# A decoder kernel on eight cores: another order of loads and of the first stage, and three normalizations by another engine

## The chip, the cores and the metric

One Trainium2 chip, all 8 NeuronCores. Each core runs the same program on 4 of the 32 batches and shares nothing with the others. The time is device microseconds of the slowest core. Engines: TensorE (PE) multiplies, VectorE (DVE), ScalarE (ACT) and GpSimd (POOL) work on elements, SyncE (SP) issues loads; ScalarE can issue loads too.

## The reference, cut to what matters

Six stages, each followed by a residual sum and a normalization without weights, numbered 0 to 5: A linear attention, B cross attention with a mask over all keys that is causal in effect, C a feed-forward with 2 shared and 4 routed experts (top 2), D self-attention with rotary embedding, E cross attention with relative bias and key mask, F a router over 8 experts of which one is evaluated with its weight.

```
layernorm(x) = (x - mean) / sqrt(var + 1e-5)
A: q, k, v = x @ W_qkv + b_qkv;  pq, pk = elu(q) + 1, elu(k) + 1        # 16 heads of 8
   attn = (pq @ (pk.T @ v)) / (pq . sum(pk) + 1e-6)                     # by head
B: softmax(mask(q k.T / sqrt(8))) v @ Wo + bo,  k, v from the context
F: softmax(x @ Wr), x @ W1 -> gelu -> @ W2, times the last expert's weight
```

Sizes: 32 x 64 tokens of 128 features, context 64 x 128 per batch, hidden width 512, all in float32.

## The kernel before

A core has 256 tokens in two tiles (`t` = 0, 1) of 128 partitions. The order on every engine is written out by hand: one function per engine (`block.sync`, `block.tensor`, ...) lists its instructions, and semaphores tie them. An engine takes its instructions strictly in this order, so whatever stands behind a waiting one waits too.

Loads. All weights lie in packs: `pa` (linear attention and masks), `pb` (B, and the key and value weights of E), `pc` (C, D, the rest), `w_ff` (experts). SP issues them in a row; ScalarE issues the first part of `pa`. `bkv` is the bias of keys and values, broadcast to 128 partitions, `row` a table with one filled row for biases that are added by a matmul with `ones`; SP waits for its zeros before it loads that row.

First stage. `lin_project` multiplies x by the key and value weights, VectorE adds `bkv`, ScalarE and VectorE make the features (`lin_features`, `lin_queries`), `lin_state` the product of keys and values, masked to heads by VectorE (`state`), `lin_out` the result with its sums. `project_context` makes keys and values of the context, for B and for E. `keep_busy` is a matmul on zeros whose result nobody reads. Keys of B and D are used masked: `k_heads` holds one copy per head of a half (`half_mask`), made by ScalarE and GpSimd.

Normalization `n`: VectorE takes statistics (`collect`), the variance and adds epsilon (`variance`), GpSimd raises it to -1/2 (`deviation`), VectorE applies it (`normalize`), TensorE transposes the result (`turn_x`), ScalarE copies the transpose to SBUF (`take_xT`). Attention layers share `attention_body` on all engines. In F the router's softmax is one GpSimd power over both tiles (`exponentiate_gate`), and its steps are `gate_step` on VectorE.

## Time and profile before

| | |
|---|---|
| median of 3 runs | 102.54 us (102.48 to 102.87) |
| profiled execution | 103.53 us |
| its span on the slowest core (core 0) | 101.5 us |
| spans of the cores | 97.3 to 101.5 us |
| busy on core 0: PE, DVE, ACT, POOL | 85.1, 48.5, 47.4, 25.9 us |
| moved by DMA | 6.46 MB in 2734 packets |

The span runs from a core's first to its last instruction; the execution's time has launch and end around it. Busy times overlap between engines, so they don't add up to the span; what sets the end is read from the chain of waits.

### The profile page before, as it was taken

The page shows a single profiled execution, that of the slowest core. Times are in us where ns is not written, and L with a number is a line of the kernel's source. Part 1 is how long each engine was busy: PE and PEld are TensorE (multiplying, and loading weights), DVE is VectorE, ACT ScalarE, POOL GpSimd, SP SyncE. Part 2 cuts the span into 40 slices and gives each one's busy share as a digit, 9 for nine tenths or more (in the row PEclk, how much of TensorE's full clock was granted, in tenths as well). Part 3 has the DMA queues.
Part 4 walks back from the last instruction along what each step waited for, and adds up shares of the span by engine and source line. Part 5 has one row for each costly group of instructions (what it writes and reads, how often), then busy time and mean ns, then how long its engine had stood idle before and what let it go on. Part 6 is the DMA issues. An engine that isn't in the chain of part 4 may idle for free.

```text
span 101.5 us, 1926 instructions; the slowest of 8 cores (97.3 to 101.5 us)
## 1 busy us (share of the span) xinstructions
PE 85.1 (84%) x733; PEld 61.0 (60%) x733; DVE 48.5 (48%) x161; ACT 47.4 (47%) x113; POOL 25.9 (26%) x39
## 2 busy tenths in 40 slices
PE   6792389499799999999999989959999979979700
PEld 2260266134588789999999967138855348737600
DVE  0205607819925439410122539997341794441271
ACT  5004109833781685675555025868422358355200
POOL 7201047440002200063000044993030000034630
PEclk9999999999999999999999999999999999999985
DMA  1989999998300000000000000000000000000001
GB/s 20 142 107 285 304 323 338 329 269 217 123 0 0 6 0 0 3 6 0 0 0 0 0 0 0 6 0 0 0 0 0 6 0 0 0 0 0 6 0 52
DMA packets 2734, 6.46 MB, mean 64 GB/s; under 512 B 291, under 2 KB 1445, under 8 KB 2726
## 3 DMA queue, kind: packets, MB, share of 16 engines
q1 hardware_dynamic: 2582, 6.14, 22.4%
q10 hardware_dynamic: 144, 0.20, 0.6%
q8 instruction: 6, 0.10, 0.4%
q14 instruction: 2, 0.02, 0.1%
HBM read 6.21 MB, written 0.13 MB: 62 GB/s over the span
## 4 chain that ended last, share of the span: by engine, by line
PE 52%; DVE 21%; DMA 10%; POOL 5%; ACT 4%; issue 3%; SPq 2%; POOLq 1%
PE ps_s L527 10%; DMA pb<-in_pack_b 10%; PE ps_m L434 7%; PE ps_s L547 5%; DVE shifted L897 4%; DVE row_max L890 4%; PE ps_t L425 4%; PE ps_m L547 4%; POOL g_exp L1069 3%; PE ps_s L357 3%; DVE qkT L885 2%; PE ps_s L291 2%; POOL rstd L1052 2%; DVE x_new L874 2%; PE ps_s L411 2%
## 5 line engine op out<-in xcount | busy, mean ns | idle before, releaser
L1052 POOL TENSOR_TENSOR rstd<-var_eps,minus_half 128x1 f32<-128x1 f32 x12 | 6.6, 553 | 45.2 <-DVE var_eps L855 30.7
L750 ACT ACTIVATE shifted<-ps_s,pc 128x256 f32<-128x256 f32 x28 | 13.0, 474 | 8.7 <-PE ps_s L527 8.7
L527 PE MATMUL ps_s<-xT,w_ff 128*128 128x256 f32 x56 | 15.9, 384 | 0.0
L291 PE MATMUL ps_s<-nothing 128*128 128x512 bf16 x27 | 9.6, 455 | 0.9 <-POOL nothing L1105 0.9
L890 DVE TENSOR_REDUCE row_max<-ps_s 128x8 f32<-128x512 f32 x12 | 8.0, 684 | 4.8 <-PE ps_s L411 4.7
L425 PE MATMUL ps_t<-pa,probs 128*128 128x128 f32 x48 | 7.3, 285 | 2.2 <-ACT probs L695 2.2
L695 ACT ACTIVATE probs<-shifted 128x512 f32<-128x512 f32 x12 | 7.3, 631 | 4.0 <-DVE shifted L897 4.0
L527 PEld LDWEIGHTS ps_s<-xT,w_ff 128*128 128x128 f32 x56 | 8.8, 191 | 0.5 <-ACT shifted L750 0.3
L425 PEld LDWEIGHTS ps_t<-pa,probs 128*128 128x128 f32 x48 | 5.0, 140 | 6.1 <-ACT probs L695 4.0
L897 DVE TENSOR_TENSOR shifted<-ps_s,row_max 128x512 f32<-128x512 f32 x12 | 8.0, 686 | 0.2
L547 PEld LDWEIGHTS ps_s<-w_ff,shifted 128*128 128x128 f32 x48 | 7.2, 191 | 0.6
L700 ACT COPY probsT<-ps_t 128x512 f32<-128x512 f32 x12 | 6.7, 584 | 1.5 <-PE ps_t L425 1.3
L547 PE MATMUL ps_s<-w_ff,shifted 128*128 128x128 f32 x48 | 7.3, 274 | 0.0
L411 PE MATMUL ps_s<-k_heads_B,qT 64*64 64x512 f32 x32 | 6.0, 608 | 0.0
L547 PEld LDWEIGHTS ps_m<-w_ff,shifted 128*128 128x128 f32 x32 | 4.8, 191 | 0.4
L1102 POOL TENSOR_TENSOR rel_lo<-probs,rel_hi 128x512 fp32r<-128x512 f32 x2 | 2.5, 1269 | 9.6 <-ACT rel_hi L670 9.6
L291 PEld LDWEIGHTS ps_s<-nothing 128*128 128x128 bf16 x27 | 3.0, 117 | 3.1 <-issue 1.4
L547 PE MATMUL ps_m<-w_ff,shifted 128*128 128x128 f32 x32 | 4.9, 274 | 0.0
L842 DVE RECIPROCAL den_inv<-ps_m 128x16 f32<-128x16 f32 x6 | 1.5, 258 | 6.5 <-PE ps_m L434 6.5
L969 DVE SCALAR_TENSOR_TENSOR y_C<-ps_m,g_weights,y_C 128x128 f32<-128x128 f32 x4 | 1.2, 346 | 5.9 <-PE ps_m L547 5.9
L547 PEld LDWEIGHTS ps_t<-w_ff,shifted 128*128 128x128 f32 x32 | 3.9, 192 | 0.1
L547 PE MATMUL ps_t<-w_ff,shifted 128*128 128x128 f32 x32 | 3.9, 275 | 0.0
(165 smaller groups left out, 154.7 us busy)
## 6 DMA issues: line engine op xcount, KB each, us to landing
w_ff<-in_w_experts SPq DMA_DIRECT2D x7, 512.0 KB, 13.4
pc<-in_pack_c SPq DMA_DIRECT2D x1, 605.0 KB, 11.9
...
pa<-in_pack_a ACTq DMA_DIRECT2D x1, 192.5 KB, 3.9
pa<-in_pack_a SPq DMA_DIRECT2D x1, 140.0 KB, 7.7
xT<-in_xT SPq DMA_DIRECT2D x1, 128.0 KB, 3.7
bkv<-in_bkv_lin SPq DMA_DIRECT2D x1, 128.0 KB, 7.3
```

What stands on the lines that cost most here:

```text
L291: pe.matmul(bank_[:], nothing[:].broadcast_to([P, P]), nothing[:].broadcast_to([P, 512]), start=True, stop=True)
L411: mm = pe.matmul(ps_s[t][half][batch(b), :], q[rows_, batch(b)], k_heads[lay.name][rows_, t * BT + b, :, :], start=False, stop=True, skip_ ...
L425: mm = pe.transpose(ps_t[half][:, i * P:(i + 1) * P], probs[:, t, first:first + 2, :], ident)
L434: mm = pe.matmul(ps_m[t][batch(b), i * 2 * HV:(i + 1) * 2 * HV], probsT[:, t, i, batch(b)], v_heads[lay.name][:, t * BT + b, i, :], start= ...
L527: pe.matmul(h_bank[j % 3][:, 0:N], w1(e, j % FB), xT[:, 1 + 3 * f, :], start=True, stop=True)\
L547: mm = pe.matmul(acc_bank[group][t][:, t * D:(t + 1) * D], h[:, k % RING, tok(t)], w2(e, j % FB), start=first and (t == 0 or group == NE), ...
L695: act.activation(probs[:, t, some, :], shifted[:, t, some, :], ACT.Exp, scale=HD**-0.5 if lay is not LAYER_E else 1.0).then_inc(s_exp, 1)
L700: act.copy(probsT[:, t, half * PAIRS:(half + 1) * PAIRS, :], ps_t[half][:])\
L750: act.activation(h[:, k % RING, :], h_bank[j % 3][:, 0:N], ACT.Relu if f == 0 else ACT.Gelu, bias=bias[:, j:j + 1]).then_inc(s_h, 1)
L890: dve.tensor_reduce(row_max[:, t, half * HH:(half + 1) * HH], ps_s[t][half][:].rearrange("p (h k) -> p h k", k=S), AX.X, ALU.max).then_inc ...
L897: dve.tensor_tensor(shifted[:, t, some, :], ps_s[t][half][:].rearrange("p (h k) -> p h k", k=S), row_max[:, t, some].unsqueeze(2).broadcas ...
L1052: pool.tensor_tensor(rstd[:, t, :], var_eps[:, t, :], minus_half[:], ALU.pow).then_inc(s_rstd, 1)
```

## The change

Loads: `bkv` is gone; its numbers stand in `row`, which is cleared second on GpSimd and loaded second on SP. The first part of `pa` holds only key and value weights, the query weight is in the second. `pb` comes in two loads, with what B's keys and values need in the first, and `x_in` between them.

First stage: the bias goes into PSUM by a matmul ahead of the product, keys and values lie in different banks, ScalarE reads the keys from PSUM, VectorE copies the values. The masked state is one multiply for each batch. `lin_out` goes ahead of the context. The first keys are masked 2 heads by ScalarE, 3 by VectorE, 3 by GpSimd (before: 4 and 4). ScalarE copies the context's values later.

Normalizations 1, 2, 3: the logarithm of variance plus epsilon and the exponential of -1/2 of it, both on ScalarE. Normalization 1 is applied to tile 0 before tile 1's statistics. Normalization 5 and the router go tile by tile, and ScalarE issues the second output.

```diff
+BY_LOG = (1, 2, 3)
+KEYS_B_ACT, KEYS_B_DVE, KEYS_B_POOL = range(0, 2), range(2, 5), slice(5, 8)
...
-    ("wkv_lin", 2 * D), ("wq_lin", D), ("bq_lin", 1), ("block_mask", D), ("head_mask", H), ("half_mask", HH),
+    ("wkv_lin", 2 * D), ("wq_lin", D), ("bq_lin", 1), ("block_mask", H * HV), ("half_mask", HH),
     ("ident", P)])
-FIRST_A = PACK_A["bq_lin"].stop
+FIRST_A = PACK_A["wkv_lin"].stop
 PACK_B, WIDTH_B = _columns([
-    ("B_wk", D), ("E_wk", D), ("B_wv", D), ("E_wv", D), ("B_bk", 1),
+    ("B_wk", D), ("B_wv", D), ("B_bk", 1), ("E_wk", D), ("E_wv", D),
...
+FIRST_B = PACK_B["B_bk"].stop
+ROWS, WIDTH_ROWS = _columns([("ones", P), ("bkv_lin", 2 * D), ("C_gate_bias", NE),
...
             sp.dma_start(xT_0[:], xT_in).then_inc(s_xT_in, 16)
-            sp.dma_start(bkv[:], bkv_lin.broadcast_to([P, 2 * D])).then_inc(s_bkv, 16)
+            sp.wait_ge(s_row_zero, 1)
+            sp.dma_start(row[0:1, :], rows).then_inc(s_rows, 16)
             sp.dma_start(pa[:, FIRST_A:], pack_a[:, FIRST_A:]).then_inc(s_pa, 16)
             sp.dma_start(ctxT[:], ctxT_in).then_inc(s_ctx_in, 16)
-            sp.dma_start(pb[:], pack_b).then_inc(s_pb, 16)
+            sp.dma_start(pb[:, 0:FIRST_B], pack_b[:, 0:FIRST_B]).then_inc(s_pb_first, 16)
             sp.dma_start(x_in[:], x.rearrange("(t p) d -> p t d", p=P)).then_inc(s_x_in, 16)
+            sp.dma_start(pb[:, FIRST_B:], pack_b[:, FIRST_B:]).then_inc(s_pb, 16)
             sp.dma_start(mask_in[:], key_mask).then_inc(s_mask_in, 16)
-            sp.wait_ge(s_zeros, 4)
-            sp.dma_start(row[0:1, :], rows).then_inc(s_rows, 16)
...
-            for t in range(T):
-                sp.wait_ge(s_x, normed(5, t))
-                sp.dma_start(out[t * P:(t + 1) * P, :], x_new[:, 5, t, :]).then_inc(s_out, 16)
+            sp.wait_ge(s_x, normed(5, 0))
+            sp.dma_start(out[0:P, :], x_new[:, 5, 0, :]).then_inc(s_out, 16)
...
+                pe.wait_ge(s_rows, 16)
+                for t in range(T):
+                    pe.matmul(ps_t[t][:, 0:D], ones, R("bkv_lin")[:, 0:D], start=True, stop=False)
+                for t in range(T):
+                    pe.matmul(ps_s[1][0][:, t * D:(t + 1) * D], ones, R("bkv_lin")[:, D:], start=t == 0, stop=False,
+                              skip_group_check=True)
                 pe.wait_ge(s_pa_first, 16)
                 pe.wait_ge(s_xT_in, 16)
                 for t in range(T):
-                    pe.matmul(ps_t[t][:, 0:2 * D], xT_0[:, tok(t)], A("wkv_lin"), start=True, stop=True)\
+                    pe.matmul(ps_t[t][:, 0:D], xT_0[:, tok(t)], A("wkv_lin")[:, 0:D], start=False, stop=True)\
                         .then_inc(s_lin_kv, 1)
+                for t in range(T):
+                    mm = pe.matmul(ps_s[1][0][:, t * D:(t + 1) * D], xT_0[:, tok(t)], A("wkv_lin")[:, D:], start=False,
+                                   stop=True, skip_group_check=True)
+                mm.then_inc(s_lin_kv, 1)
+                pe.wait_ge(s_pa, 16)
                 pe.matmul(ps_m[0][:, 0:N], A("wq_lin"), xT_0[:], start=True, stop=True).then_inc(s_lin_q, 1)
-                keep_busy(ps_s[1][1], 1)
...
+                pe.wait_ge(s_pb_first if n == "B" else s_pb, 16)
...
             for t in range(T):
                 lin_state(t)
+            keep_busy(ps_s[1][1], 3)
+            for t in range(T):
+                lin_out(t)
             project_context(0, "B")
-            for t in range(T):
-                lin_out(t)
             project_context(1, "E")
-            keep_busy(ps_s[0][0], 5)
+            keep_busy(ps_s[0][0], 2)
             pe.wait_ge(s_const, 1)
             turn_x(0, 0)
             masks(LAYER_B, 0)
             project(LAYER_B, 0)
             turn_x(0, 1)
 
-            pe.wait_ge(s_vBE, 2 * T)
-            pe.wait_ge(s_kT, 2)
-            masks(LAYER_B, 1)
             scores(LAYER_B, 0, 0)
             project(LAYER_B, 1)
             scores(LAYER_B, 0, 1)
-            for half in range(HALVES):
-                scores(LAYER_B, 1, half)
+
+            pe.wait_ge(s_vBE, 1)
+            mask(LAYER_B, 1, 0)
+            scores(LAYER_B, 1, 0)
+            pe.wait_ge(s_vBE, 2)
+            pe.wait_ge(s_kT, 2)
+            mask(LAYER_B, 1, 1)
+            scores(LAYER_B, 1, 1)
...
-            keep_busy(ps_s[0][0], 5)
+            keep_busy(ps_s[0][0], 1)
+            gate(1, 0)
+            keep_busy(ps_s[0][0], 1)
             turn_x(4, 1)
-            for t in range(T):
-                gate(1, t)
+            gate(1, 1)
...
             def take_context():
                 act.wait_ge(s_context_mm, 1)
                 act.activation(kT["B"][:], ps_s[1][0][:, N:2 * N], ACT.Identity, bias=W("B_bk")).then_inc(s_kT, 1)
-                act.wait_ge(s_zeros, 3)
-                for t in range(T):
-                    take_values("B", ps_s[1][0][:, t * BT * S:(t + 1) * BT * S], t, s_vBE)
-
                 act.wait_ge(s_pa, 16)
                 act.wait_ge(s_kT, 1)
-                for i in range(HH // 2):
+                for i in KEYS_B_ACT:
                     last = act.activation(k_heads["B"][:, :, i, :], kT["B"][:].rearrange("p (b s) -> p b s", b=BC),
                                           ACT.Copy, scale=A("half_mask")[:, i:i + 1])
                 last.then_inc(s_kh["B"], 1)
+
+            def take_values_B():
+                act.wait_ge(s_zeros, 3)
+                take_values("B", ps_s[1][0], 0, BC, s_vBE)
+
+            def take_context_E():
                 act.wait_ge(s_context_mm, 2)
-                for t in range(T):
-                    take_values("E", ps_s[1][1][:, t * BT * S:(t + 1) * BT * S], t, s_vBE)
+                take_values("E", ps_s[1][1], 0, BC, s_vBE)
...
+            def deviation(n, t):
+
+                act.wait_ge(s_eps, 1)
+                act.wait_ge(s_mean, normed(n, t))
+                act.activation(log_var[:, t, :], mean_var[:, t, 1:2], ACT.Ln, bias=eps[:]).then_inc(s_log, 1)
+                act.wait_ge(s_log, (n - BY_LOG[0]) * T + t + 1)
+                act.activation(rstd[:, t, :], log_var[:, t, :], ACT.Exp, scale=-0.5).then_inc(s_rstd, 1)
...
-                    act.activation(warm[:, 0:1], warm[:, 1:2], ACT.Gelu)
+                    act.preload_act_table_set("gelu_and_others")
+                else:
+                    deviation(lay.norm + 1, 0)
+                    deviation(lay.norm + 1, 1)
...
+            act.preload_act_table_set("natural_log_exp_and_others")
...
             feed_forward(0)
+            for t in range(T):
+                deviation(2, t)
...
+            act.wait_ge(s_x, normed(5, 1))
+            act.dma_start(out[P:2 * P, :], x_new[:, 5, 1, :]).then_inc(s_out, 16)
...
-                dve.wait_ge(s_bkv, 16)
-                for t in range(T):
-                    dve.wait_ge(s_lin_kv, t + 1)
-                    dve.tensor_tensor(kv_ones[:, t, 0:2 * D], ps_t[t][:, 0:2 * D], bkv[:], ALU.add)\
-                        .then_inc(s_lin_biased, 1)
+                dve.wait_ge(s_lin_kv, T + 1)
+                dve.tensor_copy(v_ones[:, :, :, 0:HD],
+                                ps_s[1][0][:, 0:T * D].rearrange("p (t h m) -> p t h m", t=T, h=H))\
+                    .then_inc(s_v_lin, 1)
...
+            def mask_keys_B(some):
+
+                dve.wait_ge(s_kT, 1)
+                for i in some:
+                    last = dve.tensor_scalar(k_heads["B"][:, :, i, :], kT["B"][:].rearrange("p (b s) -> p b s", b=BC),
+                                             A("half_mask")[:, i:i + 1], None, ALU.mult)
+                if i == KEYS_B_DVE[-1]:
+                    last.then_inc(s_kh["B"], 1)
...
-                if lay is LAYER_D:
+                if lay is not LAYER_E:
...
+            def router_shift(t):
+
+                logits = ps_m[t][:, t * NR:(t + 1) * NR]
+                dve.wait_ge(s_gate_mm, T + t + 1)
+                dve.tensor_reduce(g_max[:, t:t + 1], logits, AX.X, ALU.max).then_inc(s_gate, 1)
+                dve.wait_ge(s_gate, GATE_STEPS + 2 * t + 1)
+                dve.tensor_scalar(g_shifted[:, t, :], logits, g_max[:, t:t + 1], None, ALU.subtract).then_inc(s_gate, 1)
+
+            def router_weight(t):
+
+                first = GATE_STEPS + 2 * T + 3 * t
...
+                for t in range(T):
+                    router_shift(t)
+                for t in range(T):
+                    router_weight(t)
...
-                both_statistics(5, [y_F[:, t, :] for t in range(T)])
+                    dve.wait_ge(s_sum_F[t], 2)
+                    collect(5, t, y_F[:, t, :])
+                    variance(5, t)
...
-            for t in range(T):
-                normalize(0, t, y_A[:, t, :])
+            mask_keys_B(KEYS_B_DVE[0:1])
+            normalize(0, 0, y_A[:, 0, :])
+            normalize(0, 1, y_A[:, 1, :])
+            mask_keys_B(KEYS_B_DVE[1:])
...
                 pool.wait_ge(s_pa, 16)
                 pool.tensor_copy(id16[:], ident)
+                pool.tensor_copy(ident_r[:], ident)
                 pool.wait_ge(s_pb, 16)
                 pool.tensor_copy(causal[:], W("causal")).then_inc(s_const, 1)
-                pool.tensor_copy(ident_r[:], ident)
+                for t in range(T):
+                    deviation(0, t)
+                pool.wait_ge(s_kT, 1)
+                mask_keys("B", KEYS_B_POOL)
...
+                for t in range(T):
+                    pool.wait_ge(s_gate, GATE_STEPS + 2 * (t + 1))
+                    pool.tensor_tensor(g_exp[:, t, :], base_e[:, t, :], g_shifted[:, t, :], ALU.pow)\
+                        .then_inc(s_gate_exp, 1)
...
+            pool.memset(row[:], 0.0).then_inc(s_row_zero, 1)
...
             for n in "BED":
                 pool.memset(v_heads[n][:], 0.0).then_inc(s_zeros, 1)
-            pool.memset(row[:], 0.0).then_inc(s_zeros, 1)
             make_constants()
-            pool.wait_ge(s_kT, 1)
-            mask_keys("B", slice(HH // 2, HH))
-            for t in range(T):
-                deviation(0, t)
             add_output_bias(LAYER_B)
-            for t in range(T):
-                deviation(1, t)
             split_relative_bias()
-            for t in range(T):
-                deviation(2, t)
             for t in range(T):
                 mask_turned_keys(t)
             add_output_bias(LAYER_D)
             mask_keys("E", slice(0, HH))
-            for t in range(T):
-                deviation(3, t)
             for t in range(T):
                 deviation(4, t)
             exponentiate_gate()
```

Three places show it in the order of instructions. TensorE at the start, before (`row` is the table of biases, `nothing` the zeros of `keep_busy`):

```order
L291 MATMUL ps_s<-nothing 128x512 x7
L301 MATMUL ps_t<-pa,xT 128x256 x2
L303 MATMUL ps_m<-xT,pa 128x256
L291 MATMUL ps_s<-nothing 128x512
L311 MATMUL ps_s<-kv_ones,phi_k 128x129 x2
L311 MATMUL ps_t<-kv_ones,phi_k 128x129 x2
L326 MATMUL ps_s<-ctxT,pb 128x256
L329 MATMUL ps_s<-pb,ctxT 64x64 x8
L318 MATMUL ps_m<-state,phi_q 64x144 x4
L326 MATMUL ps_s<-ctxT,pb 128x256
L329 MATMUL ps_s<-pb,ctxT 64x64 x8
L291 MATMUL ps_s<-nothing 128x512 x5
```

and now:

```order
L301 MATMUL ps_t<-row 128x128 x2
L303 MATMUL ps_s<-row 128x128 x2
L308 MATMUL ps_t<-pa,xT 128x128 x2
L311 MATMUL ps_s<-pa,xT 128x128 x2
L315 MATMUL ps_m<-xT,pa 128x256
L324 MATMUL ps_s<-v_ones,phi_k 128x144 x2
L324 MATMUL ps_t<-v_ones,phi_k 128x144 x2
L292 MATMUL ps_s<-nothing 128x512 x3
L332 MATMUL ps_m<-state,phi_q 64x144 x4
L340 MATMUL ps_s<-ctxT,pb 128x256
L343 MATMUL ps_s<-pb,ctxT 64x64 x8
L340 MATMUL ps_s<-ctxT,pb 128x256
```

Bias products stand ahead of the projection, the products with `state` ahead of both contexts. Three `keep_busy` stand where one stood, in another place; behind the last row shown there are 2 for 5.

GpSimd up to the first biases of the output, before:

```order
L1057 CAST id<-pa 128x128
L1059 CAST causal<-pb 128x64
L1060 CAST ident_r<-pa 128x128
L1062 ISA
L1062 TENSOR_SCALAR key_neg<-mask_in 2x128
L1064 CAST select<-pb 2x128
L1084 TENSOR_TENSOR k_heads_B<-kT_B,pa 128x4x256
L1052 TENSOR_TENSOR rstd<-var_eps,minus_half 128x1 x2
L1078 TENSOR_SCALAR xT_bias<-xT,pb 128x128 x2
```

and now:

```order
L1123 CAST id<-pa 128x128
L1124 CAST ident_r<-pa 128x128
L1126 CAST causal<-pb 128x64
L1118 ISA
L1118 TENSOR_TENSOR rstd<-var_eps,minus_half 128x1 x2
L1156 TENSOR_TENSOR k_heads_B<-kT_B,pa 128x4x192
L1132 TENSOR_SCALAR key_neg<-mask_in 2x128
L1134 CAST select<-pb 2x128
L1150 TENSOR_SCALAR xT_bias<-xT,pb 128x128 x2
```

The two powers (`rstd`) moved ahead of the key masks, `key_neg` and `select` behind them, and both still stand behind `causal`, which needs the last part of `pb`.

VectorE between the first variances and layer B, before:

```order
L855 TENSOR_SCALAR var_eps<-mean_var 128x1
L874 TENSOR_SCALAR x_new<-y_A,mean_var,rstd 128x128 x2
L890 TENSOR_REDUCE row_max<-ps_s 128x8
L897 TENSOR_TENSOR shifted<-ps_s,row_max 128x512
L890 TENSOR_REDUCE row_max<-ps_s 128x8
```

and now:

```order
L886 BN_AGGR mean_var<-stats 128x2
L890 TENSOR_SCALAR var_eps<-mean_var 128x1
L915 TENSOR_SCALAR k_heads_B<-kT_B,pa 128x4x64
L908 TENSOR_SCALAR x_new<-y_A,mean_var,rstd 128x128 x2
L915 TENSOR_SCALAR k_heads_B<-kT_B,pa 128x4x64 x2
L933 TENSOR_REDUCE row_max<-ps_s 128x8
L940 TENSOR_TENSOR shifted<-ps_s,row_max 128x512
```

One key mask stands ahead of the two `x_new`, two behind them.

## Rows read from the trace of the kernel before

**Rows 1.** The page, the chain that ended last by engine.

```profile
PE 52%; DVE 21%; DMA 10%; POOL 5%; ACT 4%; issue 3%; SPq 2%; POOLq 1%
```

**Rows 2.** The cores: span and mean granted TensorE clock.

```profile
core 0: 101.5 us, clock 0.984
core 1: 97.3 us, clock 0.982
```

**Rows 3.** The chain of waits, core 0: start, us, what.

```profile
2.58 10.35 DMA pb<-in_pack_b
```

**Rows 4.** The chain of waits, core 1.

```profile
2.57 7.15 DMA pb<-in_pack_b
```

**Rows 5.** The DMA issues of core 0: queue, KB, us to landing.

```profile
pa<-in_pack_a ACTq DMA_DIRECT2D x1, 192.5 KB, 3.9
pa<-in_pack_a SPq DMA_DIRECT2D x1, 140.0 KB, 7.7
...
bkv<-in_bkv_lin SPq DMA_DIRECT2D x1, 128.0 KB, 7.3
ctxT<-in_ctxT SPq DMA_DIRECT2D x1, 128.0 KB, 7.9
x_in<-in_x SPq DMA_DIRECT2D x1, 128.0 KB, 11.0
```

**Rows 6.** Stretches of core 0: busy by engine, PEclk, DMA share, GB/s.

```profile
2.00:4.00 2.00, 2.00 (x5) 0.46 (x3) 0.51 (x6) 0.63 (x2) 1.09 (x2) 1.00 1.59 206
4.00:6.00 2.00, 1.37 (x4) 1.14 (x4) 0.00 (x0) 0.00 (x0) 0.00 (x0) 1.00 0.39 30
6.00:8.00 2.00, 2.00 (x5) 0.85 (x4) 0.00 (x0) 0.00 (x0) 0.00 (x0) 1.00 0.84 149
20.00:36.00 16.00, 15.29 (x193) 10.41 (x193) 8.50 (x21) 8.45 (x19) 2.42 (x5) 1.00 0.36 103
```

**Rows 7.** Timeline of core 0, first scores: start, us, engine, line, operation.

```profile
4.68 2.07 PE L301 MATMUL ps_t<-pa,xT 128*128 128x256 f32 x4 [0.63 <-DMA pa<-in_pack_a]
...
13.06 1.19 PE L326 MATMUL ps_s<-ctxT,pb 128*128 128x256 f32 x2 [1.90 <-DMA pb<-in_pack_b]
...
15.83 0.17 DVE L819 TENSOR_SCALAR den<-ps_m 128x16 f32<-128x16 f32 x1 [3.43 <-PE ps_m L318]
15.91 1.92 POOL L1084 TENSOR_TENSOR k_heads_B<-kT_B,pa 128x1024 f32<-128x1024 f32 x1 [1.76 <-ACT kT_B L645]
...
16.79 1.18 DVE L835 TENSOR_TENSOR y_A<-heads,x_in 128x128 f32<-128x128 f32 x1
...
18.93 1.16 POOL L1052 TENSOR_TENSOR rstd<-var_eps,minus_half 128x1 f32<-128x1 f32 x2 [1.10 <-DVE var_eps L855]
...
20.00 0.30 PE L348 MATMUL ps_m<-pa,x_new 128*128 128x128 f32 x1 [1.29 <-DVE x_new L874]
...
21.61 1.08 PE L411 MATMUL ps_s<-k_heads_B,qT 64*64 64x512 f32 x4
```

**Rows 8.** Timeline of core 1, TensorE, the same stage.

```profile
9.86 0.67 PE L326 MATMUL ps_s<-ctxT,pb 128*128 128x256 f32 x2 [1.37 <-DMA pb<-in_pack_b]
```

**Rows 9.** Small operations, timeline of core 0.

```profile
34.03 1.06 ACT L664 COPY probs<-ps_s 128x512 f32<-128x512 f32 x1
...
37.08 0.20 ACT L740 ACTIVATE g_exp<-g_shifted 128x8 f32<-128x8 f32 x1
...
58.41 1.07 POOL L1052 TENSOR_TENSOR rstd<-var_eps,minus_half 128x1 f32<-128x1 f32 x2 [11.97 <-DVE var_eps L870]
```

**Rows 10.** The groups of instructions, ScalarE on 256 columns.

```profile
L750 ACT ACTIVATE shifted<-ps_s,pc 128x256 f32<-128x256 f32 x28 | 13.0, 474 | 8.7 <-PE ps_s L527 8.7
```

**Rows 11.** Timeline of core 0, the end.

```profile
92.64 2.91 POOL L1069 TENSOR_TENSOR g_exp<-base_e,g_shifted 128x16 f32<-128x16 f32 x1 [2.14 <-DVE g_shifted L939]
...
96.73 0.60 DVE L1000 SCALAR_TENSOR_TENSOR y_F<-ps_t,g_probs,y_F 128x128 f32<-128x128 f32 x2
...
99.18 0.35 DVE L874 TENSOR_SCALAR x_new<-y_F,mean_var,rstd 128x128 f32<-128x128 f32 x1 [0.17 <-POOL rstd L1052]
```

123 lines of the change are left out of this document (62 added, 61 removed).

## The prediction

> **What bounds the kernel now.** I read the cores first, then the chain of waits, then the stage in which the chain sits on a load. The eight cores run the same program and differ: core 0 needs 101.5 us and core 1 97.3 [rows 2]. The chain of core 0 begins with the load of `pb`, issued at 2.58 and landed 10.35 us later, at 12.93; on core 1 the same load lands at 9.72 [rows 3, 4]. From that landing to the end core 0 takes 88.6 us and core 1 87.6, so nearly all of the difference between cores is when `pb` lands. On the whole chain TensorE has 52%, VectorE 21%, DMA 10% [rows 1]. So two things can be won: the time before the first scores, and small waits of a serial program after them.
>
> In core 0's start the landings are (issue plus median): first part of `pa` 4.62, `bkv` 8.47, second part of `pa` 9.34, `ctxT` 10.00, `pb` 12.93, `x_in` 14.05 [rows 5]. Between 4 and 6 us the DMA engines are 39% busy and move 30 GB/s, against 206 before and 149 after [rows 6]. That lull sits where `bkv`, one row of 1 KB fetched 128 times, is the next to land.
>
> TensorE waits for `pb` until 13.06, does one key and value projection of the context, and only then the products of the linear attention, whose sums VectorE reads from 15.83. At 16.79 one addition of two SBUF operands takes 1.18 us, beside a GpSimd multiply that runs from 15.91 to 17.83. The first power of GpSimd comes at 18.93, the first transpose at 20.00, the first scores at 21.61 [rows 7].
>
> **The change: the start.** (a) Loads. `bkv` goes. Its place cost 8.47 - 4.62 = 3.85 us, where another load of 128 KB (`ctxT`) cost 10.00 - 9.34 = 0.66 [rows 5]; so I take 3.2 us off the last landing of the set, 14.05, which is now that of the rest of `pb`: 10.9. New is that SP waits for a GpSimd memset before its second issue. That memset is wider, and second on GpSimd, so I expect it at about 1.7, and the following issues some 0.5 us later than now. I take 11.5 for `pb`, with 10.9 and 14.0 (nothing saved) as ends. Its small first part stands ahead of `x_in`, and lands at about 8 to 9.
>
> (b) Projection. The four matmuls of the bias row and the four that follow have twice the columns of today's two, which took 2.07 us [rows 7]: at that rate 4.1 us, at the rate of core 1 (0.67 for a 256-column product against 1.19 on core 0 [rows 7, 8]) about 2.3. I take 3.0, from 4.3 (when the row should land) to 7.3; the query product ends at 8.3. It waits for the second part of `pa` too, which I expect before 7.5. From there two activations (under 0.47 each [rows 10]: 0.9), one VectorE operation (0.4), the first product of the linear attention (0.5) put the reading of the sums at 10.1 instead of 15.83. Ends: 9.3 and 11.6. The addition on VectorE and the wait for `bkv` are gone; the copy of the values takes the place of the first and lies beside ScalarE's exponentials. The merged state multiplies (4 for 8) save some 0.3 us on VectorE, in front of the last product only.
>
> (c) From the sums to the first transpose it is 20.00 - 15.83 = 4.17 us now. The stalled addition falls back to the 0.27 of an unhindered one, since GpSimd masks after its powers: 4.17 - 0.9 = 3.3. One key mask of VectorE stands ahead of the first normalization: +0.3, so 3.6, and 13.7. TensorE has two contexts and two fills to do in that time: at core 1's rate (0.67 for the keys [rows 8], about as much for the values) 0.3 + 2.6 + 0.5 = 3.4, so it is ready at 13.5; the second context needs all of `pb`, 11.5 + 1.3 + 0.5 = 13.3. Three ends within 0.4 us: I take 13.8. What was hidden behind the load of `pb` is now all close to the path.
>
> (d) First scores now follow the transpose by 1.61 us. The masks: GpSimd's three heads cost 3/4 of 1.92, 1.44 us [rows 7], and can't start before its second power ends, at about 13.6; so 15.1. VectorE does two more masks behind its second normalization, 0.5 us. If they must wait until GpSimd is done: 15.6. I take the first scores at 15.8 instead of 21.61: **-5.8**.
> The Trainium skill (SBUF — State Buffer, Who interferes with whom) says that VectorE and GpSimd share a port pair as a lock, which a VectorE instruction takes when it has two SBUF inputs, and also a `tensor_scalar` or copy whose source and target are both in SBUF. The addition of 1.18 us shows the first kind; no row here shows the second, to which the new masks and the first normalizations belong. By the page the two masks wait; otherwise the scores come at 15.4. The result differs by 0.4 us.
>
> **The change: after the start.** (e) Layer B. The two mask products of tile 1 move behind the first scores, into a stretch where VectorE's reductions set the pace. But ScalarE now takes the values and E's keys there, and the last scores wait for it: three steps of 256 columns, near 0.47 each [rows 10], ending near the first exponential. +0.2, ends 0 and +0.6.
>
> (f) Norms 1, 2, 3. GpSimd's two powers take 1.07 us [rows 9] and have a small VectorE addition before each; instead there are two ScalarE activations of about 0.20 each (the exponential of 8 numbers [rows 9]). Per tile 0.35 less. A logarithm is not in the trace; bounds for a pair are 0.4 and 0.9, from no gain to half a microsecond. Norm 2 stands bare on the path: -0.3. Norm 3 lies beside TensorE, which is full of mask products: 0. In norm 1 the second tile's pair stands ahead of the copy of xT on ScalarE, whose queue then holds a copy of 1.06 us [rows 9] and the second xT: what is won is lost again, 0, ends -0.3 and +0.3.
>
> (g) The end. GpSimd's power of 16 columns takes 2.91 us, its power of one column half of 1.07 [rows 9, 11]. A line through these gives about 1.65 for 8 columns; ends 0.55 and 2.91. The first half starts at about 91.4 rather than 92.64, the second follows: 94.7 rather than 95.55. The statistics of tile 0 go ahead of tile 1's last sum, so that a power of 0.55 lies beside VectorE. From the exponential's end to tile 0's last sum it is 96.73 - 95.55 = 1.18 now, with two bias sums in it; with one it is 0.9: 95.6. Sum, statistics, aggregate and addition of tile 0 take 1.1 (96.7), those of tile 1 1.0 (97.7), its power 0.65 (98.35), its normalization 0.35: 98.7 rather than 99.53 [rows 11]: **-0.8**. TensorE's last product is ready at 95.7, so even a free exponential gives at most -1.1; two of 2.91 would give +1.7. The second output goes out by ScalarE's queue, which waits for nothing else: 0.
>
> **The sum.** -5.8 + 0.2 - 0.3 - 0.8 = -6.7 us against the profiled span of 101.5: 94.8. That execution took 103.53 in all, the median of the runs shown is 102.54. Taking the difference over: **95.8 us**. On a core where `pb` lands early the gain is only some 2 us; but the slowest core sets the time, and the three ends under (c) leave the cores closer together.
>
> **Rivals.** R1, slow TensorE. The same 256-column product takes 1.19 us on core 0 and 0.67 on core 1 [rows 7, 8], though the granted clock stands at 1.00 in every stretch I read [rows 6]; TensorE had idled ahead of both. With fewer fills (3 and 2 for 1 and 5) the stage under (c) could run at the slow rate. The two contexts then take 2.2 us each (1.8 times 1.3, rounded down) instead of 1.3, and the product before them 0.3 more: +2.0, 97.8. Against it: the new order leaves TensorE hardly a gap over 0.6 us.
> R2, the lock hits the wrong instruction. If the keys' projection comes late, VectorE's first mask with it, GpSimd's 1.44 us of masks start before the first normalization, which has an SBUF source and would wait behind it: +1.4, 97.2. For it: 16.79 [rows 7]. Against: the powers stand ahead of the masks.
> R3, the loads are not lighter. If the lull of 4 to 6 us belongs to the start of any load and not to `bkv`, the rest of `pb` lands at 14.0: the transpose comes at 15.8, 2.0 us later: 97.8. For it: core 1's landing is early with the same list.
> R4, slower than before. TensorE stays at the slow rate from the contexts until the first feed-forward. Its 15.3 us of work between 20 and 36 us [rows 6] at 1.8 times would be 12 us more; if over 4.7 us of that falls on the chain beside R1's 2.0, the whole gain is gone. With half of it on the chain: 95.8 + 2.0 + 6.1 = 103.9.
> R5, it does not do what it says: the logarithm costs a table load each time. The built order has one load at the start and one ahead of the Gelu, as now; I leave it under one in a hundred.
>
> **From cases to numbers.** Forecast 0.56 (own range 94.6 to 96.9), R1 0.15, R2 0.10, R3 0.15, R4 0.03, R5 and others 0.01. The range of 8 in 10 takes in R1 to R3 and the better ends of (b) and (g): 94.2 to 98.7. Faster by over 0.5% (what a measurement of this kernel can tell) 0.95, within 0.5% 0.02, slower 0.03.
>
> **What would show it.** In the profile after: `pb` whole at 11 to 12 on the slowest core, no stretch at 30 GB/s, and cores within some 2 us; VectorE's first read of sums at 10.1; its addition of `x_in` back at 0.27; context products at 0.7, not 1.2 (R1); the first normalization right after the first power, the later key masks stretched over 0.5 us beside GpSimd's mask (the lock; R2 if it is the normalization); first scores near 15.8; pairs of ScalarE activations of 0.2 in three norms; two exponentials of some 1.65 us. The forecast is wrong if the first scores come after 17, or if the stretch from there to the end is not 79 us, give or take 0.7, against 79.9 now.

## The result

The changed kernel is faster: over the compared executions its time is 0.9505 of the kernel before, with a 95% interval of 0.9417 to 0.9592. The profiled execution took 97.43 us, another one 97.99, against 102.48 to 103.33 before. The median over its executions is 100.75, because in three of five one or two cores ran 6 to 8 us longer at a lower clock, which the comparison leaves out, while none of the 27 executions of the kernel before that stand beside the experiments took over 103.55 us.

The prediction was 95.8 us, in a range of 94.2 to 98.7. The range held the time, the value was 1.6 us low. Its sum gave -6.7 us, the trace shows -6.1: a start that won a little more than foreseen, and a loss in layer B five times as large.

### The profile page after: what moved, and what is told of

It reads as the page before. It is cut to its first block, busy times and chain, and to the rows that moved or that the text cites. A ratio compares the mean times of both kernels' runs of the same rounds, so it can differ in the third digit from the quotient of the medians.

```text
span 95.4 us, 1942 instructions; the slowest of 8 cores (94.7 to 95.4 us)
## 1 busy us (share of the span) xinstructions
PE 84.8 (89%) x741; PEld 60.9 (64%) x741; DVE 49.5 (52%) x158; ACT 48.1 (50%) x117; POOL 22.9 (24%) x34
## 4 chain that ended last, share of the span: by engine, by line
PE 64%; DVE 20%; POOL 6%; ACT 4%; issue 3%; POOLq 1%; ACTq 0%
PE ps_s L541 11%; PE ps_m L448 7%; PE ps_s L292 6%; PE ps_s L561 6%; PE ps_s L425 5%; PE ps_t L439 4%; PE ps_m L561 4%; POOL g_exp L1140 3%; DVE x_new L908 3%; DVE shifted L940 3%; PE ps_s L371 3%; DVE row_max L933 3%; DVE qkT L928 3%; PE ps_s L355 2%; POOL rstd L1118 2%
## 5 line engine op out<-in xcount | busy, mean ns | idle before, releaser
L292 PE MATMUL ps_s<-nothing 128*128 128x512 bf16 x23 | 8.6, 456 | 0.9 <-POOL nothing L1177 0.9
L1118 POOL TENSOR_TENSOR rstd<-var_eps,minus_half 128x1 f32<-128x1 f32 x6 | 3.4, 568 | 23.7 <-DVE var_eps L890 23.7
L425 PE MATMUL ps_s<-k_heads_B,qT 64*64 64x512 f32 x32 | 7.3, 610 | 0.3 <-DVE k_heads_B L915 0.3
L1165 POOL TENSOR_TENSOR k_heads_D<-qkT,pa 128x512 f32<-128x512 f32 x2 | 2.1, 1046 | 15.9 <-DVE qkT L928 15.9
L908 DVE TENSOR_SCALAR x_new<-ps_t,mean_var,rstd 128x128 f32<-128x128 f32 x6 | 2.4, 408 | 3.4 <-ACT rstd L698 2.7
L292 PEld LDWEIGHTS ps_s<-nothing 128*128 128x128 bf16 x23 | 2.5, 121 | 2.6 <-issue 1.4
## 6 DMA issues: line engine op xcount, KB each, us to landing
pc<-in_pack_c SPq DMA_DIRECT2D x1, 605.0 KB, 10.3
```

Of the source, the lines that this page charges most:

```text
L292: pe.matmul(bank_[:], nothing[:].broadcast_to([P, P]), nothing[:].broadcast_to([P, 512]), start=True, stop=True)
L425: mm = pe.matmul(ps_s[t][half][batch(b), :], q[rows_, batch(b)], k_heads[lay.name][rows_, t * BT + b, :, :], start=False, stop=True, skip_ ...
L1118: pool.tensor_tensor(rstd[:, t, :], var_eps[:, t, :], minus_half[:], ALU.pow).then_inc(s_rstd, 1)
```

## The profile after

First the chain by engine, from the page. DMA had 10% of it [rows 1] and is gone; TensorE has 64% for 52%.

```profile
PE 64%; DVE 20%; POOL 6%; ACT 4%; issue 3%; POOLq 1%; ACTq 0%
```

The cores, span and mean granted clock, which lay between 97.3 and 101.5 us [rows 2], now lie within 0.7 us:

```profile
core 0: 95.3 us, clock 0.982
core 6: 94.7 us, clock 0.995
core 7: 95.4 us, clock 0.998
```

The DMA issues of core 7, the slowest (queue, KB, us to landing), and the stretch from 4 to 6 us (length, then busy time of PE, PEld, DVE, ACT, POOL, granted clock, DMA share, GB/s). They answer to [rows 5, 6]:

```profile
pb<-in_pack_b SPq DMA_DIRECT2D x1, 449.5 KB, 6.8
pa<-in_pack_a SPq DMA_DIRECT2D x1, 204.5 KB, 4.9
pb<-in_pack_b SPq DMA_DIRECT2D x1, 128.5 KB, 5.1
```

```profile
4.00:6.00 2.00, 2.00 (x11) 2.00 (x11) 0.17 (x2) 0.00 (x0) 0.00 (x0) 1.00 0.77 190
```

190 GB/s stand where there were 30. The rest of `pb`, issued at 3.80, lands at 10.6; its first part, issued at 2.82, at 7.9.

The timeline of core 7 up to the first scores (start, us, engine, line, operation), against [rows 7]:

```profile
9.91 0.17 DVE L852 TENSOR_SCALAR den<-ps_m 128x16 f32<-128x16 f32 x1 [0.22 <-PE ps_m L332]
...
10.81 0.29 DVE L868 TENSOR_TENSOR y_A<-heads,x_in 128x128 f32<-128x128 f32 x1
...
12.76 0.34 DVE L908 TENSOR_SCALAR x_new<-y_A,mean_var,rstd 128x128 f32<-128x128 f32 x1
...
13.23 1.48 POOL L1156 TENSOR_TENSOR k_heads_B<-kT_B,pa 128x768 f32<-128x768 f32 x1
13.24 0.30 PE L362 MATMUL ps_m<-pa,x_new 128*128 128x128 f32 x1
...
13.29 1.50 DVE L908 TENSOR_SCALAR x_new<-y_A,mean_var,rstd 128x128 f32<-128x128 f32 x1 [0.19 <-POOL rstd L1118]
...
14.71 0.64 DVE L915 TENSOR_SCALAR k_heads_B<-kT_B,pa 128x256 f32<-128x256 f32 x2
...
15.50 1.08 PE L425 MATMUL ps_s<-k_heads_B,qT 64*64 64x512 f32 x4 [0.33 <-DVE k_heads_B L915]
```

The sums are read at 9.91 instead of 15.83, the addition of `x_in` is back at 0.29 us from 1.18, and the first scores start at 15.50 instead of 21.61. One row is out of line: the second normalization takes 1.50 us where the first takes 0.34, and it ends with GpSimd's mask.

Behind the first scores, TensorE on the same core:

```profile
16.92 1.07 PE L425 MATMUL ps_s<-k_heads_B,qT 64*64 64x512 f32 x4
...
17.93 0.39 PE L374 MATMUL ps_s<-causal,id 128*128 128x512 bf16 x1
...
18.25 1.08 PE L425 MATMUL ps_s<-k_heads_B,qT 64*64 64x512 f32 x4
...
19.26 0.39 PE L374 MATMUL ps_s<-causal,id 128*128 128x512 bf16 x1
...
19.58 1.07 PE L425 MATMUL ps_s<-k_heads_B,qT 64*64 64x512 f32 x4
```

The same stage before, on core 0:

```profile
23.04 1.93 PE L411 MATMUL ps_s<-k_heads_B,qT 64*64 64x512 f32 x12
24.91 0.66 PE L425 MATMUL ps_t<-pa,probs 128*128 128x128 f32 x4
```

From the second score product to the first transpose of probabilities (20.58) TensorE now works without a gap, 3.66 us, where it was 23.04 to 24.91 on core 0 before, 1.87 us. The difference is 1.79 us, and the stage grew by 1.05: before, TensorE waited for the second probabilities (0.52 us idle at 26.30), and now it comes late enough to find them ready.

Since every core runs the same program, times measured from its own first scores agree to 0.04 us between cores (where the clock holds), and are the best measure of the later stages. In us from the first scores, core 0 before and core 7 after, with the change of each stage between two marks:

| Mark | before | after | change of the stage |
|---|---|---|---|
| first scores themselves, from the span's start | 21.61 | 15.50 | -6.11 |
| first product on transposed probabilities, layer B | 5.49 | 6.54 | +1.05 |
| first product of feed-forward C | 14.32 | 15.20 | -0.17 |
| first transpose of norm 2 | 37.79 | 38.48 | -0.19 |
| first product of feed-forward F | 70.32 | 71.06 | +0.05 |
| end of the last normalization | 77.92 | 77.90 | -0.76 |

The sum is -6.1 us, the difference of the spans (101.5 and 95.4). The end on core 7, against [rows 11]:

```profile
86.05 3.26 POOL L1140 TENSOR_TENSOR g_exp<-base_e,g_shifted 128x8 f32<-128x8 f32 x2 [0.93 <-DVE g_shifted L1005]
...
90.26 0.34 DVE L1062 SCALAR_TENSOR_TENSOR y_F<-ps_t,g_probs,y_F 128x128 f32<-128x128 f32 x1
...
93.05 0.35 DVE L908 TENSOR_SCALAR x_new<-y_F,mean_var,rstd 128x128 f32<-128x128 f32 x1 [0.45 <-POOL rstd L1118]
```

Two powers of 8 columns take 3.26 us, 1.63 each, and the first is ready 1.6 us before the second.

## Experiments

Each kernel is compared with the kernel before, run beside it. The changed kernel is called "after" here.

### Layer B: where did 1.05 us come from?

**Late masks in the kernel before** (one part of the change alone):

```diff
-            pe.wait_ge(s_vBE, 2 * T)
-            pe.wait_ge(s_kT, 2)
-            masks(LAYER_B, 1)
             scores(LAYER_B, 0, 0)
             project(LAYER_B, 1)
             scores(LAYER_B, 0, 1)
+            pe.wait_ge(s_vBE, 2 * T)
+            pe.wait_ge(s_kT, 2)
             for half in range(HALVES):
+                mask(LAYER_B, 1, half)
                 scores(LAYER_B, 1, half)
```

> The kernel before, with one part of the change alone: the two mask products of tile 1 in layer B stand among the scores, one ahead of each score product of tile 1, as in the changed kernel. ScalarE's order is that of before, so nothing is late for the masks. Theory 1 (the order on TensorE): the three score products of 128x512 that run in 1.93 us side by side take about 1.07 us each once a mask product stands between them, so the first product on the probabilities' transpose (attend) comes 6.5 us after the first scores instead of 5.5, and the time rises by about 1.0 us (0.6 to 1.2), to 103.5. Rival: what was lost in layer B after the change is ScalarE's wait for the keys of E; then this kernel stays at 5.5 us and within 0.3 us of before.

Measured: 1.0129 of the time before (1.0048 to 1.0209), some 1.3 us. TensorE on core 0:

```profile
22.42 1.08 PE L411 MATMUL ps_s<-k_heads_B,qT 64*64 64x512 f32 x4
23.43 0.39 PE L360 MATMUL ps_s<-causal,id 128*128 128x512 bf16 x1
23.75 1.07 PE L411 MATMUL ps_s<-k_heads_B,qT 64*64 64x512 f32 x4
24.75 0.39 PE L360 MATMUL ps_s<-causal,id 128*128 128x512 bf16 x1
25.07 1.08 PE L411 MATMUL ps_s<-k_heads_B,qT 64*64 64x512 f32 x4
```

All eight cores reach the mark of layer B at 6.54 instead of 5.48 or 5.49. ScalarE's order is the old one, so the rival is out: the place of the masks on TensorE makes the whole 1.05 us.

**The two masks side by side** in after, the two scores of tile 1 behind them:

```diff
             mask(LAYER_B, 1, 0)
-            scores(LAYER_B, 1, 0)
...
             mask(LAYER_B, 1, 1)
+            scores(LAYER_B, 1, 0)
             scores(LAYER_B, 1, 1)
```

> The changed kernel, with the two mask products of tile 1 next to each other, and the two score products of tile 1 behind them next to each other. The second mask still waits for ScalarE's copy of the keys of E (end 18.46). Theory 1: the two score products run in about 1.3 us together instead of 2.4 with the mask between them; the masks end near 18.9, the scores near 20.2 instead of 20.6, and the time falls by 0.3 us (0.1 to 0.5), the wait for ScalarE taking the rest of the 1.05 us. Rival (only the wait for ScalarE counts, not the neighbours): scores end at 20.6 and the time is the same.

Measured: 0.9494 (0.9449 to 0.9539), by time no different from after. The trace tells it apart, core 0:

```profile
17.48 0.39 PE L374 MATMUL ps_s<-causal,id 128*128 128x512 bf16 x1
...
18.16 0.38 PE L374 MATMUL ps_s<-causal,id 128*128 128x512 bf16 x1 [0.29 <-ACT kT_E L679]
18.47 1.09 PE L425 MATMUL ps_s<-k_heads_B,qT 64*64 64x512 f32 x8
19.49 0.66 PE L439 MATMUL ps_t<-pa,probs 128*128 128x128 f32 x4
```

Eight matmuls take 1.09 us, as long as four alone: the two halves, on rows 0 to 63 and 64 to 127 of the array, run at the same time. That it is the rows, and not the equal shape alone, shows in one product by itself: its four matmuls have one shape and one half of the rows, and they start in two pairs 0.48 us apart (16.47 and 16.95). The mark comes at 5.90 instead of 6.54, and 0.38 us of the gain are still there at feed-forward C (14.82 for 15.20). The second mask does wait for ScalarE, 0.29 us. In the profiled execution the slowest core (3) had its clock at 1.2 GHz from about 18 to 21 us and reached the mark at 7.16, which hid the gain.

**The other order of halves** in the kernel before, 1, 1, 0 for 1, 0, 1 (VectorE's maxima wait for both):

```diff
-            for half in range(HALVES):
+            for half in (1, 0):
                 scores(LAYER_B, 1, half)
```

> The kernel before, with the two score products of tile 1 in layer B in the opposite order, so that the three adjacent ones use the halves of the rows in the order 1, 1, 0 instead of 1, 0, 1. Theory 1a: they run side by side because neighbours use different halves of TensorE's rows; then the three take about 2.4 us instead of 1.93. Rival 1b: it is enough that neighbours have the same shape (64x64 weights), with no 128x128 product between them to wait for; then they take 1.93 us as before.

Measured: 102.74 us in a single execution, and the three products take 1.93 us on cores 0 and 6, as before. My expectation was wrong, not the theory: in both orders one half of the rows has two products to do, and the time is that of two, so this experiment tells nothing apart. What does is the pair above, two products on different rows in the time of one, while matmuls of one product on the same rows stand 0.48 us apart.

**Contexts in other banks**, so that all four masks stand ahead of the scores again, in the time in which TensorE waits:

```diff
-                pe.matmul(ps_s[1][i][:, N:2 * N], W(f"{n}_wk"), ctxT[:], start=True, stop=True)
+                pe.matmul(ps_t[i][:, N:2 * N], W(f"{n}_wk"), ctxT[:], start=True, stop=True)
...
             turn_x(0, 1)
+            masks(LAYER_B, 1)
...
```

> The changed kernel, with the keys and values of the contexts projected into the two banks that the transposes use later, so that all four mask products stand ahead of the first scores while TensorE waits for the second normalization, and the score products of (0,1), (1,0) and (1,1) stand side by side. Theory 1: these three take 1.9 to 2.0 us again, and attend comes 5.5 us after the first scores instead of 6.54, the time falls by 1.0 us to about 96.4. Rival: ScalarE's copies of E (end 18.46) then hold the first transposes of the probabilities, and only 0.4 to 0.6 us are won.

Measured: 0.9499 (0.9428 to 0.9571). The mark is at 5.48 or 5.49 on all cores, and feed-forward C at 14.14 on all but one: the whole 1.05 us are back, and ScalarE holds nothing up. The time fell less (best 97.29). In the profiled execution, of 99.09 us, core 2 ended its last normalization 79.36 us after its first scores, where most cores did so after 76.8: it lost 2.5 us by its clock.

### The start

**The broadcast back in after**, second in SyncE's queue; nothing waits for it:

```diff
             sp.dma_start(xT_0[:], xT_in).then_inc(s_xT_in, 16)
+            sp.dma_start(bkv[:], rows[:, ROWS["bkv_lin"]].broadcast_to([P, 2 * D])).then_inc(s_bkv, 16)
```

> The changed kernel, with the broadcast load put back: one row of 1 KB fetched 128 times, second in SyncE's queue; nothing waits for it. Theory 3 (it was this load that made the others late): a stretch of some 2 us at 30 GB/s appears between 4 and 6 us, the rest of pb lands at 12.5 to 13.9 instead of 10.6, and the time rises by 1.5 to 3 us. Rival (the lull belonged to something else, such as the order of the large loads, or the row's own queue place): the landings move by 0.7 us at most, for one more issue and 128 KB, and the time rises by less than 0.7 us.

Measured: 1.0297 (1.0211 to 1.0383), slower than before. Core 5, with the latest start: the issues and the stretch of 4 to 6 us:

```profile
pb<-in_pack_b SPq DMA_DIRECT2D x1, 449.5 KB, 8.7
...
bkv<-in_rows SPq DMA_DIRECT2D x1, 128.0 KB, 6.0
```

```profile
4.00:6.00 2.00, 0.05 (x1) 0.00 (x0) 0.17 (x2) 0.00 (x0) 0.00 (x0) 1.00 0.46 50
```

The lull is back, 50 GB/s where this core moved 184 in after, and the rest of `pb`, issued at 3.88, lands at 12.6. The small row, on which TensorE's first product now waits, comes late too: TensorE starts on it at 7.39, and not at 3.91. The first scores of core 5 come at 19.97, 4.5 us later than the slowest of after, more than I expected. The rest of the loss is of another kind: cores 0 and 4 had their first scores early, at 17.43 and 16.55, and yet were slowest, with 104.6 and 103.8 us; more on that below.

**The kernel before without the broadcast** (it leaves the bias out: VectorE waits for the second part of `pa` and adds columns of `pa` in its place):

```diff
-            sp.dma_start(bkv[:], bkv_lin.broadcast_to([P, 2 * D])).then_inc(s_bkv, 16)
...
```

> The kernel before, with one load alone left out: the broadcast of the bias row. VectorE adds columns that are already there (of pa) in its place, so the bias itself is left out of the computation. Theory 3: without it the lull of 30 GB/s is gone, and pb lands some 3 us earlier on the slowest core, at 9 to 10 instead of 12.93; the first scores come 2.5 to 3.5 us earlier on the slowest core, and the time falls by 2.5 to 3.5 us, about half of what the whole change brought at the start. Rival (the place in the queue of pb and x_in, the smaller pa and the row made the start faster): pb lands 0.7 us earlier at most. A second rival: pb lands earlier, but TensorE's slow clock in that stage (1.19 us for a product of 256 columns) takes part of it back, and the time falls by 1 to 2 us.

Measured: 0.9719 (0.9637 to 0.9801). On core 2, the slowest:

```profile
pb<-in_pack_b SPq DMA_DIRECT2D x1, 578.0 KB, 7.7
```

Issued at 2.10, `pb` lands at 9.8 instead of 12.93 [rows 3]; the slowest core's first scores come at 17.56 instead of 21.61. So of the 6.11 us, 4.05 belong to this one load if the two profiled executions are compared. The one of before was a late one: in the late masks and the other order of halves, whose start is the same, the slowest core's first scores come at 20.99 and 20.94, which leaves 3.4 us for the load; the time itself fell by 2.8%, 2.9 us. The load's cost differs by core: `pb` takes 7.2 to 10.3 us from issue to landing over the eight cores with it, and 6.5 to 7.7 without. Why some cores pay 3 us and others next to nothing stays open.

**And the first context behind the linear attention**, on top of it:

```diff
-            project_context(0, "B")
             for t in range(T):
                 lin_out(t)
+            project_context(0, "B")
```

> The kernel before without the broadcast (so without the bias), and with one more edit: the first context projection, which waits for pb, stands behind the products of the linear attention instead of ahead of them. Theory 7: what the start gained beyond the lighter loads (first scores 17.56 on the slowest core without the broadcast, 15.50 in the changed kernel) is that the sums of the linear attention no longer stand behind pb. The sums are then read at 9 instead of 11.75 on the slowest core, VectorE waits for x_in until about 10.3, and the first scores come at 15.3 to 15.8, 1.8 to 2.2 us earlier than without the broadcast alone; as layer B keeps its old order, the time is 97.0 to 98.5. Rival: the gain was in the key masks and powers (a new order on GpSimd and VectorE), which this kernel doesn't have; then the first scores stay above 16.8.

Measured: 0.9952 (0.9915 to 0.9988), worse than without this edit. The theory fails, and the rival is right in part. On core 0:

```profile
8.72 0.17 DVE L818 TENSOR_SCALAR den<-ps_m 128x16 f32<-128x16 f32 x1
...
11.14 1.91 POOL L1083 TENSOR_TENSOR k_heads_B<-kT_B,pa 128x1024 f32<-128x1024 f32 x1 [0.68 <-ACT kT_B L644]
...
13.01 1.07 POOL L1051 TENSOR_TENSOR rstd<-var_eps,minus_half 128x1 f32<-128x1 f32 x2
13.59 0.35 DVE L873 TENSOR_SCALAR x_new<-y_A,mean_var,rstd 128x128 f32<-128x128 f32 x1 [2.10 <-POOL rstd L1051]
...
13.82 1.13 ACT L638 COPY v_heads_E<-ps_s 64x128 f32<-64x128 f32 x4
...
14.08 0.30 PE L347 MATMUL ps_m<-pa,x_new 128*128 128x128 f32 x1 [1.11 <-DVE x_new L873]
...
15.24 0.27 ACT L673 COPY xT<-ps_m 128x128 f32<-128x128 f32 x1
```

The sums are there by 8.05 to 10.47 on the eight cores, but GpSimd masks keys for 1.91 us before it comes to the powers, and the first scores stay at 16.0 to 18.2. From sums to first scores it is 7.8 us here on core 0, for 5.78 in the kernel before and 5.59 in after. The 2.0 us more than before have two parts. The transpose comes 5.36 us after the sums instead of 4.17, 1.2 us, by the powers behind the mask. From it to the first scores it is 2.45 us instead of 1.61, 0.8 us, since ScalarE still copies E's values and keys (from 13.82) before it copies `xT` at 15.24; the change moved these copies as well. So early sums alone win next to nothing at the first scores: on core 0 the sums are 2.05 us earlier than without this edit (8.72 for 10.77), the scores 0.26 (16.53 for 16.79). What the powers first or the copies later are worth by themselves, with late sums or early ones, was not run.

TensorE idles 1.11 us ahead of the transpose. Cores 2 and 7 then run part of layer B at half clock, reach feed-forward C 17.7 and 17.9 us after their first scores instead of 14.3, and set the time.

**No key mask on GpSimd** in after, three on ScalarE and five on VectorE:

```diff
-KEYS_B_ACT, KEYS_B_DVE, KEYS_B_POOL = range(0, 2), range(2, 5), slice(5, 8)
+KEYS_B_ACT, KEYS_B_DVE = range(0, 3), range(3, 8)
...
```

> The changed kernel, with GpSimd's three key masks taken over by ScalarE (one more, three in all) and VectorE (two more, five in all). Theory 2 (the lock): the second normalization took 1.50 us because GpSimd's mask of 1.48 us ran beside it; without that mask it takes 0.34 us, its transpose comes at 13.8 instead of 14.84, and the first scores come when VectorE's four last masks are done, at 14.9 to 15.1 instead of 15.50 on the slowest core; the time falls by 0.5 us (0.3 to 0.9 if layer B's later wait for ScalarE shortens too). Rival: the 1.50 us are VectorE's own (for instance a wait for the power), and the time rises by 0.6 us, for two more masks on VectorE.

Measured: 0.9498 (0.9447 to 0.9549). Core 0:

```profile
13.14 0.30 PE L362 MATMUL ps_m<-pa,x_new 128*128 128x128 f32 x1
13.18 0.43 DVE L908 TENSOR_SCALAR x_new<-y_A,mean_var,rstd 128x128 f32<-128x128 f32 x1 [0.19 <-POOL rstd L1118]
...
14.96 0.65 PE L425 MATMUL ps_s<-k_heads_B,qT 64*64 64x512 f32 x2 [0.57 <-DVE k_heads_B L915]
```

The normalization takes 0.43 instead of 1.50 us, and the scores follow the first transpose by 1.82 instead of 2.26 us. The stall was GpSimd's doing, and cost 0.44 us of start, not the 1.16 us by which the instruction was longer: VectorE's added masks and the queries end close behind. The time shows nothing of it; the spans of the eight cores, 94.2 to 96.0, are spread wider than the gain.

### After the start

**Norms 1 to 3 on GpSimd again** in after, with GpSimd's powers and VectorE's additions back in their lists:

```diff
-BY_LOG = (1, 2, 3)
+BY_LOG = ()
...
```

> The changed kernel, with the powers of norms 1, 2 and 3 back on GpSimd (and VectorE's small addition ahead of each), in the order of before. Theory 4: the pairs on ScalarE won 0.18 us in norm 1 (from attend to the first feed-forward 8.65 us against 8.83 in the kernel before with late masks) and 0.19 us in norm 2 (23.28 against 23.47 from there to the transpose), nothing in norm 3; so here the last normalization comes 0.35 us later after the first scores than in the changed kernel, 78.2 instead of 77.9 where the clock holds. Rival (my prediction): norm 1 gives 0, norm 2 0.3. Second rival: the difference belongs to something else in these stages, and the stages don't move.

Measured: 0.9585 (0.9543 to 0.9628). Feed-forward C starts 0.29 later (15.49 for 15.20), norm 2 costs 0.19 more (23.47 for 23.28 us from there to its transpose), norm 3 nothing; together 0.48 us at the last normalization (78.36). The pair on ScalarE, norm 2 of core 7 in after:

```profile
53.01 0.30 ACT L696 ACTIVATE log_var<-mean_var,eps 128x1 f32<-128x1 f32 x1 [2.23 <-DVE mean_var L899]
53.34 0.20 ACT L698 ACTIVATE rstd<-log_var 128x1 f32<-128x1 f32 x1
```

**The old end** in after: one power of 16 columns, and both tiles' sums and statistics together:

```diff
-                for t in range(T):
-                    pool.wait_ge(s_gate, GATE_STEPS + 2 * (t + 1))
-                    pool.tensor_tensor(g_exp[:, t, :], base_e[:, t, :], g_shifted[:, t, :], ALU.pow)\
-                        .then_inc(s_gate_exp, 1)
+                pool.wait_ge(s_gate, GATE_STEPS + 2 * T)
+                pool.tensor_tensor(g_exp[:], base_e[:], g_shifted[:], ALU.pow).then_inc(s_gate_exp, 1)
...
```

> The changed kernel with the old end: GpSimd raises all 16 columns of the router at once, VectorE's sums, quotients and bias sums follow for both tiles together, and the statistics of norm 5 come after both last sums. Theory 5 (my term g): the last normalization comes 0.75 us later after the first scores where TensorE's clock holds, 78.6 to 78.7 instead of 77.9, and the exponential ends 74.7 us after them instead of 73.8; the time rises by 0.7 us. Rival: in the changed kernel TensorE's last product, not the exponential, ends last; then the old end costs less, 0.3 to 0.5 us.

Measured: 0.9523 (0.9483 to 0.9564). Core 1:

```profile
87.47 2.91 POOL L1145 TENSOR_TENSOR g_exp<-base_e,g_shifted 128x16 f32<-128x16 f32 x1 [2.18 <-DVE g_shifted L1005]
```

The exponential ends at 74.70 instead of 73.8, the last normalization at 78.67 instead of 77.87: 0.80 us, where the clock holds. The time rises by some 0.4 us only (98.08 to 98.19 for 97.43 and 97.99). A likely reason, though these executions have no trace: on cores that lose their clock in feed-forward F the old end costs next to nothing, for they end at 79.13 with it and at 79.06 without.

**Two more fills** ahead of the transpose of norm 4:

```diff
                 elif lay is LAYER_B:
                     relative_bias(BIAS_KEYS[4:10])
+                else:
+                    keep_busy(ps_s[0][0], 2)
```

> The changed kernel with two more fills of TensorE ahead of the transpose of norm 4, where it idled 0.70 us (84.27 on core 7), and nothing else. Theory 6: the 1.2 us that some cores lose at the end (core 0: 1.2 GHz from 85.2 to 89 us, last normalization 79.06 us after the first scores) come from the idle time just before; with the fills every core ends 77.9 us after its first scores. The slowest core had not lost them, so the time falls by 0 to 0.4 us. Rival: the fall has another cause, and one to three of eight cores still end at 79 or later; the time is the same.

Measured: 0.9502 (0.9442 to 0.9561), the time of after. One core of eight (2) still ended at 79.07, as one (0) did in after. So these fills don't cure it; the rival stands.

### A better version

The banks, no mask on GpSimd, and the two fills together, from the diffs above:

> The kernel of the banks, with GpSimd's key masks given to ScalarE (three) and VectorE (five), and with two more fills of TensorE ahead of the transpose of norm 4, where it idled 0.70 us just ahead of a fall of its clock on some cores (core 0 of the changed kernel: 1.2 GHz from 85.2 to 89 us, and the last normalization 79.06 us after the first scores instead of 77.9). Theories 1 and 2 add: first scores 0.4 us earlier, attend 5.5 us after them; together 1.4 us less than the changed kernel, about 96.0 us. With the clock held in the last feed-forward no core has the 1.2 us. Rival: the fills change nothing of the clock, some core still ends at 78 and more after its first scores, and the slowest core's time is not below 96.5.

Measured: 0.9373 (0.9330 to 0.9415), 96.32 to 96.74 us: some 1.3 us below the 97.43 and 97.99 of after. It beats both kernels. The profiled execution took 101.49 us, and one core of it, core 0, shows what the kernel is still exposed to: at 24.4 us TensorE stood still for 1.9 us in the middle of its own products, waiting for nothing that the trace names, and ran at half clock from 26.7 to 37.6.

## Why the prediction came out as it did

**(a) Loads.** Foreseen 11.5 for `pb`, came 10.6, just below my lower end; the first part at 7.9 (8 to 9 foreseen). The 3.2 us for the broadcast were measured alone as 3.1 between the slowest cores (12.93 to 9.8), and as 2.0 where it was put back (12.6 for 10.6). R3 is refuted.

**(b) Projection.** The sums at 10.1, came 9.91, but two errors cancelled, and that is luck. The query product ended at 7.61 and not at 8.3. From there to the sums it took 2.3 us and not 1.8, because VectorE's multiplies of the masked state, ahead of the last feature (8.41) and behind it (9.18), stand on the way for about 0.5 us, and I had put nothing for them.

**(c) To the transpose.** 3.6 us, came 3.33 (13.24 against 13.8). Right in order and size. R1 did not occur: the context products took 0.67 to 0.70 us on all eight cores.

**(d) First scores.** 15.8, came 15.50. The size was right, the mechanism half. I had the two late masks wait for GpSimd; in truth the second normalization was caught first (1.50 us), then the masks ran free (0.64 for two). It is R2 one instruction later: I had VectorE reach its normalization ahead of GpSimd's mask, but the mask starts when the second power is done, and the normalization needs just that power. The Trainium skill (SBUF — State Buffer, Who interferes with whom) says that the engine which issues first keeps the shared ports for its whole instruction and the other is blocked. The rows agree (GpSimd at 13.23, VectorE at 13.29, both done within 0.1 us of each other), and without GpSimd's mask the same normalization took 0.43 us.

**(e) Layer B: the step that failed.** I gave +0.2, with +0.6 as the end, "where VectorE's reductions set the pace". It was +1.05. The 0.2 stood for a wait for ScalarE, and there was none: its copy of E's keys ended at 18.46, ahead of the mask at 19.26. The masks themselves I put at nothing. The trace of before showed one row of twelve matmuls in 1.93 us beside one of four in 1.08, and I did not ask why three products take less than two times one. A product of another shape between them ends the overlap, and TensorE sets the pace. The Trainium skill (TensorEngine Tiling (Array Packing), Tiling Modes) says that the array's tiles (four in its 64x64 mode) can work in parallel, and that a change of tiling mode drains the engine; by that rule the masks belong outside the group of scores. The rows agree with both: two products in 1.09 us, and a mask that starts only 1.01 us after the score product ahead of it.

**(f) Norms.** Norm 2: -0.3, came -0.19, since the logarithm takes 0.30 and not 0.20. Norm 1: 0, but the experiment shows -0.29, my own lower end; against before only 0.17 of it is seen, and where the other 0.12 goes stays open. Norm 3: 0, came +0.05.

**(g) The end.** -0.8, came -0.76, by the parts foreseen (powers of 1.63 us for 1.65). What I left out is that it holds only at full clock.

**R4, which I gave 0.03.** It said that TensorE stays slow from the contexts to the first feed-forward, for 103.9 us. Three of five executions of after took 103.5, 104.29 and 105.78 us. They have no trace, but the kernel with two more fills, which is the same up to norm 4, has one such core (3): a granted clock of 0.50 from 22 to 36 us, and feed-forward C 22.55 us after the first scores instead of 15.2, in an execution of 106.61 us. The fall comes later than R4 had it, behind the first scores and not at the contexts, but its price was about right, and 0.03 was too low.

**The sum.** The forecast's sign for "wrong", a stretch from first scores to end outside 79 give or take 0.7 us, was met: it is 79.9. Errors hid each other in part: the start by 0.3 and norm 1 by 0.2 on one side, layer B by 0.85 and norm 2 by 0.1 on the other. A further 1.0 us is of the base: I took the difference off the median of 102.54, but it was worked out on an execution of 103.53 us, and both kernels need 2.0 us around their slowest core's span (103.53 and 101.5, 97.43 and 95.4). The execution of 103.53 us had a late start (see the experiment without the broadcast): the usual gain is the ratio's, some 5.1 us, and not the 6.1 of the two traces.
